# Adding an output bias on TensorE: one product of 128 rows per block in place of two of 32 rows per pair of blocks

**Profile.** How to read it: one execution, slowest core, us unless ns; L and a number is a source line. 1 busy time by engine, 2 the same in 40 slices (tenths; PEclk the granted TensorE clock), 3 DMA queues, 4 the chain that set the end, 5 groups by cost and what they waited for, 6 DMA issues and landing times.

```text
span 640.7 us, 15599 instructions
## 1 busy us (share of the span) xinstructions
PE 589.6 (92%) x3723; PEld 445.9 (70%) x3723; DVE 495.2 (77%) x1331; ACT 570.1 (89%) x1332; POOL 322.9 (50%) x572
## 2 busy tenths in 40 slices
PE   1017999999999999999999999999999999999997
PEld 0015777777777777777777777777777777777776
DVE  4846787787788788788788778778788778877774
ACT  1674599999999999999999999999999999999993
POOL 7667654644654654654564645645645545511000
PEclk9998999999999999999999999999999999999999
DMA  7466789888989889988889888988989889876324
GB/s 261 133 205 187 241 253 294 266 277 267 287 276 295 273 257 299 278 264 285 284 256 281 284 263 289 283 258 290 283 255 296 266 265 301 263 229 210 121 100 152
DMA packets 123884, 162.21 MB, mean 253 GB/s; under 512 B 19987, under 2 KB 58128, under 8 KB 123852
## 3 DMA queue, kind: packets, MB, share of 16 engines
q10 hardware_dynamic: 53122, 99.67, 48.0%
q1 hardware_dynamic: 64458, 49.32, 25.4%
q0 software_dynamic: 6272, 12.86, 6.6%
HBM read 97.39 MB, written 64.40 MB: 253 GB/s over the span
## 4 chain that ended last, share of the span: by engine, by line
PE 90%; POOL 3%; DMA 2%; ACT 2%; DVE 2%; issue 1%; ACTq 0%; POOLq 0%; DVEq 0%
PE ps_o L1088 30%; PE ps_u L1075 27%; PE ps_h L1068 16%; PE ps_h L1060 13%; PE ps_o L1084 5%; DMA xs_t<-in_x,ind_t 2%; POOL xs_t L494 1%; ACT h_t L937 1%; POOL z_t L511 1%; DVE stats L611 0%; ACT uT L955 0%; ACTq L349 0%; DVE e_stats L630 0%; POOL reach L462 0%; ACT hT L950 0%
## 5 line engine op out<-in xcount | busy, mean ns | idle before, releaser
L937 ACT ACTIVATE h_t<-x_t,nbias,rstd 128x128 f32<-128x128 f32 x784 | 321.3, 488 | 1.4 <-DVE nbias L761 0.9
L1088 PEld LDWEIGHTS ps_o<-w_sb,uT 128*128 128x128 f32 x1568 | 198.8, 192 | 70.2 <-issue 69.2
L494 POOL DMA_INDIRECT xs_t<-in_x,ind_t x196 | 198.4, 1012 | 58.5 <-issue 52.1
L798 DVE TENSOR_TENSOR o_t<-ps_o,x_t 128x512 f32<-128x512 f32 x196 | 133.8, 683 | 116.5 <-PE ps_o L1088 116.5
L1088 PE MATMUL ps_o<-w_sb,uT 128*128 128x128 f32 x1568 | 216.5, 281 | 0.0
L1075 PE MATMUL ps_u<-hT,w_sb 128*128 128x512 f32 x392 | 204.7, 604 | 3.7 <-ACT hT L950 3.6
L1060 PE MATMUL ps_h<-ident,h_t 128*128 128x128 f32 x784 | 118.6, 274 | 34.8 <-issue 34.8
L511 POOL TENSOR_SCALAR z_t<-xs_t,rstd,nbias 128x128 f32<-128x128 f32 x184 | 83.0, 457 | 130.3 <-DVE nbias L761 76.0
L611 DVE BATCH_NORM_STATS2 stats<-x_t 128x6 f32<-128x256 f32 x392 | 147.1, 418 | 0.0
L955 ACT ACTIVATE uT<-ps_u,b_sb 128x512 f32<-128x512 f32 x196 | 132.8, 678 | 3.6 <-PE ps_u L1075 3.6
L1068 PE MATMUL ps_h<-sel,m_hi 128*128 128x344 f32 (+1 forms) x392 | 125.3, 333 | 0.3 <-DVE m_lo L772 0.3
(11 more groups left out here) (83 smaller groups left out, 209.6 us busy)
## 6 DMA issues: line engine op xcount, KB each, us to landing
out<-o_t ACTq DMA_DIRECT2D x97, 512.0 KB, 3.3
x_t<-in_x ACTq DMA_DIRECT2D x91, 512.0 KB, 5.5
v_t<-msgs SPq DMA_DIRECT2D x294, 66.0 KB
msgs<-z_t SPq DMA_DIRECT2D x48, 264.0 KB
ea_t<-in_edge_attr SPq DMA_DIRECT2D x48, 256.0 KB
xs_t<-in_x,ind_t POOLq DMA_INDIRECT x196, 3.1
x_t<-in_x SPq DMA_DIRECT2D x6, 512.0 KB, 9.0
ind_t<-in_indices SPq DMA_DIRECT2D x43, 4.0 KB, 5.2
```

The source lines that it names most:

```text
L494: pool.indirect_dma_start(out=xs_t[:, slot, j, :], out_offset=None, in_=x, in_offset=bass.IndirectOffsetOnAxis(ap=ind_t[:, slot, 0, j:j + ...
L798: ve.tensor_tensor(o_t[:, s, :, :].rearrange("p j f -> p (j f)"), ps_o[c % 4][:], x_t[:, c, :, :].rearrange("p j f -> p (j f)"), ALU.add). ...
L937: last = sc.activation(h_t[:, c % H_SLOTS, j, :], x_t[:, c, j, :], ACT.Relu, bias=nbias[:, k, o + j:o + j + 1], scale=rstd[:, k, o + j:o + ...
L1088: last = te.matmul(ps[:, 128 * j:128 * j + 128], uT[:, c % 4, 128 * j:128 * j + 128], w2_sb[:], start=(j == 0 and not with_b2), stop=(j == ...
```

**Starting point.**

| quantity | before |
|---|---|
| median of 3 runs | 639.6 us (639.39 to 641.46) |
| the profiled execution | 642.53 us, span 640.7 us, granted clock 0.997 |
| TensorE matmul busy | 589.6 us (92%) |
| ScalarE busy | 570.1 us (89%) |
| VectorE busy | 495.2 us (77%) |
| GpSimd busy | 322.9 us (50%) |
| TensorE's share of the chain that ended last | 90% |

**Task.**

```python
h = jnp.maximum(_layernorm(x, axis=-1), 0.0)
# inside the layer:
msg = jax.nn.relu(h[src] + edge_attr)
agg = jax.ops.segment_sum(msg, dst, num_segments=h.shape[0])
u = jax.nn.relu(((1.0 + eps) * h + agg) @ W1 + b1)
out = x + u @ W2 + b2
```

**Modification.** Before, at every even block, two products of 32 rows and 512 columns write b2 into the banks of this block and the next one: one uses rows 0 to 31, the other rows 32 to 63, with the same contents. After, every block has its own product of all 128 rows (three rows with the parts of b2, the rest zero). The wait for the bank is then made at every block, for the add of four blocks earlier. The mask that put b2's parts a second time at row 32 goes, and b2's rows are copied for 128 instead of 64 rows.

```diff
-            pool.wait_ge(s_pool, 5)
-            nc.gpsimd.affine_select(out=b2_mask[:], in_=b2_mask[:], compare_op=ALU.not_equal, fill=1.0, base=-32,
-                                    pattern=[[-1, 3]], channel_multiplier=1)
...
-            sc.activation(b2_rows[0:64, :, :], b2_mix[0:64, :].unsqueeze(1).broadcast_to([64, TILES, D]),
+            sc.activation(b2_rows[:, :, :], b2_mix[:, :].unsqueeze(1).broadcast_to([128, TILES, D]),
                           ACT.Copy).then_inc(s_der, 1)
...
             def down(i, c):
                 ps = ps_o[c % 4]
                 with_b2 = not b2_by_dve(i, c)
-                if c % 2 == 0:
-                    at_least(pe, o_ready, no(i, c) - 2)
-                    for b in range(2 if with_b2 else 0):
-                        rows = slice(32 * b, 32 * b + 32)
-                        te.matmul(ps_o[(c + b) % 4][:], b2_ones[rows, :], b2_rows[rows, :, :].rearrange("p j f -> p (j f)"),
-                                  start=True, stop=False, skip_group_check=True)
+                at_least(pe, o_ready, no(i, c) - 3)
+                if with_b2:
+                    te.matmul(ps[:], b2_ones[:], b2_rows[:, :, :].rearrange("p j f -> p (j f)"), start=True, stop=False,
+                              skip_group_check=True)
                 pe.wait_ge(uT_ready, no(i, c) + 1)
```

More of the change, by code:

```diff
@@ L1114, in dense @@
                     pe.wait_ge(g_uT, n + 1)
-                    te.matmul(ps_o[0][:], b2_ones[0:32, :], b2_rows[0:32, :, :].rearrange("p j f -> p (j f)"),
+                    te.matmul(ps_o[0][:], b2_ones[:], b2_rows[:, :, :].rearrange("p j f -> p (j f)"),
                               start=True, stop=False, skip_group_check=True)
```

**Forecast.** The prediction took TensorE to bound the kernel where the change acts. b2 would cost 0.46 instead of 0.49 us per pair, 2.8 us less over 92 pairs: 639.6 - 2.8 = 636.8, say 637 us, between 633.5 and 641.5.

**After the run.** The kernel now needs 0.93% less time.

| quantity | before | after |
|---|---|---|
| median (4 runs each) | 639.99 us (639.39 to 641.46) | 633.81 us (633.53 to 635.97) |
| ratio | 1 | 0.9907, 95% interval 0.9879 to 0.9935 |
| span of the profiled execution | 640.7 us | 631.9 us |
| TensorE matmul busy | 589.6 us (92%) | 582.3 us (92%) |
| ScalarE busy, 300 to 400 us | 96.61 us | 97.22 us |

The kernel became 6.2 us faster. The two profiled spans lie 8.8 us apart, more than the medians: the one of before also has a longer edge gather in its start-up chain (7.12 us against 5.40), and TensorE's granted clock was 0.83 in the mean from 60 to 70 us (a part of them at 1.2 in place of 2.4 GHz), against 1.00 in the kernel after. The steady stretch is free of both and is read here.

What follows compares the result with a forecast made beforehand.

Steps and rivals of the forecast that it cites:

- The mechanism: On TensorE, weight loads of b2 and the down product behind it, exposed before, hide behind full products; b2's load took 0.09 us.
- the sum: On TensorE, b2 costs 0.49 us per pair before and 0.46 after; over 92 pairs 2.8 us less.
- The first term: b2's old cost on TensorE, 0.49 us per pair: 2.27 us in the block with b2 against 1.78 without.
- The second term: b2's new cost on TensorE: two full products of 0.32 - 0.09 = 0.23 us each, 0.46 us per pair.
- The way to slower: On TensorE, new products cannot run side by side; at 0.27 us each, 0.54 per pair, near 644 us; slower by over 0.3%: 0.17.
- ScalarE's slack: ScalarE, busy 96.61 of 100 us from 300 to 400 us, must keep its small slack for TensorE's savings to reach the end time.

**Why the prediction was right, and where its size was off.**

**The main cause.** On TensorE, which by its records had no gap in the steady stretch, a product of part of the rows between full products cost some 0.30 us beyond its 0.22 us of columns. The old kernel paid this once per pair of blocks. The new product has the shape of its neighbours and pays only its columns. The kernel went from 639.99 to 633.81 us. With the new product cut to 32 rows and nothing else changed it took 685.22 us; with the full product placed and waited for as in the old kernel it took 633.57 us. Shape is the cause; placement and the looser wait are not.

**The mechanism, as forecast.** The prediction said that the weight loads of b2 and of the down products behind it were exposed before and would hide afterwards. They do: the load of b2 now stands 0.42 us ahead of its product and that of the down products 0.21 us ahead, where with part of the rows both start together with their products. The eight down products fall from 1.09 to 0.89 us where a pair had its b2 before. The Trainium skill's page "TensorEngine Tiling (Array Packing)", section Key Properties, states that changing the tiling mode drains TensorE. The runs agree that the change is what costs: a second product of 32 rows right behind the first added 0.21 us, its columns alone, and the passage in and out 0.30 us. That TensorE drains in the passage is the page's statement; no record here shows it as such.

**Where the size was off: the sum.** The prediction took the up and down products of a block with b2 (2.27 us) less those of its neighbour without (1.78 us), so b2 cost 0.49 us per pair before; after the change it reckoned with 2 x 0.23 = 0.46 us. It forecast 2.8 us; 6.2 us were measured. The first term was mis-sized: it counted the up product's 0.86 against 0.89 us as a saving in the block with b2. That 0.03 us alternates with the order of the selection products and is still there when every block carries b2. So the old cost was 0.32 us for the two products and 0.20 us in the down products, 0.52 us. The second term was slightly high: each new product measured 0.22 us. The difference is 0.52 - 0.44 = 0.08 instead of 0.03 us in an undisturbed pair, over 92 pairs 7.4 us. A difference of two nearly equal numbers turned 0.05 us of error in its terms into a factor of more than two.

That the measured 633.81 us lie inside the range of 633.5 to 641.5 us is partly luck. They are 0.3 us above its lower end, and the 7.4 us by themselves would have led to 632.6 us, outside it. Blocks in which ScalarE came late (below) gave back a part of the gain that the prediction had mis-sized.

**The way to slower.** The prediction feared that two products one after the other lose what two side by side saved, and that each would go at the rate of the selection products, 0.27 us. They do lose it: 0.44 against 0.32 us. But each takes 0.22 us, and the 0.20 us saved in the down products is more. The second product side by side came at no time, for a single product of 32 rows per block cost 0.32 us too.

**ScalarE's slack.** The prediction made its gain depend on ScalarE's small slack. It held in most blocks, not in all. ScalarE was busy for 97.22 of 100 us instead of 96.61. Between 100 and 580 us the up product started within 0.13 us of the end of ScalarE's hT in 22 of 163 blocks, before the change in 1 of 161; where the chain shows such a block, the up product cost 0.98 us instead of 0.89. So the mean pair fell from 5.975 to 5.912 us only, by 0.06 instead of 0.08 us, which gives 5.8 us over 92 pairs beside the 6.2 us measured. This is read from the rows; no run with a faster ScalarE tested it. By the same reading a further gain on TensorE would not come back whole.

**What to carry to other kernels.**

A small product that uses a quarter or half of TensorE's rows amid full ones should be priced with what happens around it: look whether the weight loads of it and of its successor start ahead of their products, and whether the successor takes longer than elsewhere. Filling the unused rows with zeros can be cheaper than saving them, even where products that ran side by side then run one after the other. Where part-row products are needed, putting them side by side or in a row pays the passage once. When two blocks are compared for a price of some hundredths of a microsecond, take away first what alternates between them for another reason. An engine that is busy for all of a stretch by its records can still start late, since the records overlap: compare the distances of starts over many blocks.

**What the runs showed of the hardware.**

- A passage from full products to products of 32 or 64 rows and back cost about 0.30 us (three pieces of about 0.10 us), the same for 32 and 64 rows (685.22 and 685.74 us).
- Products of 512 bf16 columns were 0.21 to 0.22 us apart, at a granted clock of 1.00, in full shape and within a run of the same part shape. The lengths of single records hide this: 379 ns for the full product, 384 ns for a single one of 32 rows.
- Two products of 32 rows on different rows took 0.32 us together, as long as one alone. On the same rows and into the same bank, one after the other, they took 0.53 us.
